# Part of a router's top-2 choice moved into the tail of the feed-forward stage before it

## The edit

The choice is written as a generator, `choices`, that does one operation on VectorE at each step. For 48 of the 64 tiles it is driven from the feed-forward stage's tail, two steps a turn, in its last six turns; for the other 16 it runs at the head of the routing stage. The second choice is taken from the logits, where the first choice's expert is pushed far down, and not from the probabilities. The second gate is the first gate times the exponential of the logits' difference. GpSimd's constants for the search are written in the feed-forward stage's tail. The turned rows have two PSUM banks, and in the tail TensorE turns a group before it routes the one ahead of it. The constant `STEEP` becomes 2^62.

```diff
+BY_DVE = 3 * TILES // 4
-def skewed(eng, steps, unroll, head, stages):
+def skewed(eng, steps, unroll, head, stages, at_end=None, late=None):
...
-        at(i, None)
+        at(i, None, at_end or stages)
+        if late:
+            late(i - steps)
...
+        def choices(v, t, done, logits_ready):
...
+            def link(ins):
+                count[0] += 1
+                ins.then_inc(done, 1)
+                v.wait_ge(done, count[0])
...
+            of, largest = logits, top
+            for which in (first_is, second_is):
+                link(v.tensor_reduce(largest[:, t], of[:, t, :], AX.X, ALU.max))
+                yield
+                link(v.tensor_tensor(both_are[:, t, :], of[:, t, :], over_experts(largest[:, t]), ALU.is_equal))
+                yield
+                link(v.tensor_tensor(both_are[:, t, :], both_are[:, t, :], by_weight, ALU.mult))
+                yield
+                link(v.tensor_reduce(weight[:, t], both_are[:, t, :], AX.X, ALU.max))
+                yield
+                link(v.tensor_tensor(which[:, t, :], both_are[:, t, :], over_experts(weight[:, t]), ALU.is_equal))
+                if which is first_is:
+                    yield
+                    link(v.scalar_tensor_tensor(out=below[:, t, :], in0=first_is[:, t, :], scalar=NEVER, in1=logits[:, t, :],
+                                                op0=ALU.mult, op1=ALU.add))
+                    of, largest = below, second
+            yield
+            v.tensor_tensor(both_are[:, t, :], first_is[:, t, :], second_is[:, t, :], ALU.add)
+            v.tensor_tensor(below[:, t, :], logits[:, t, :], over_experts(top[:, t]), ALU.subtract)
+            link(v.tensor_tensor(apart[:, t], second[:, t], top[:, t], ALU.subtract))
...
+            pX = [pst("m_pX0"), pst("m_pX1")]
...
+                def late(i):
+                    if i == 0:
+                        constants()
+                        bases(1, EXPERTS)
+                    elif i < 8:
+                        search_tables(2 * (i - 1), 2 * i)
+                skewed8(g_, [(0, residual_bias), (8, add_x), (11, keep)], late=late)
...
+                picks = choices(v, slice(0, BY_DVE), s_pick_v, s_lg)
+
+                def pick(g, m):
+                    if g >= GROUPS - 6:
+                        next(picks, None)
+                        next(picks, None)
...
+                        at_end=[(6, mlp_out), (9, statistics(2, of_x1)), (6, statistics(1, of_at)), (9, moments(2)), (6, moments(1)),
+                                (10, invert(2)), (7, invert(1)), (1, invert(0)), (2, apply0), (8, apply1), (11, apply2), (13, pick),
+                                (13, logit)])
...
-                    need(pe, s_xlT, g, 1)
+                    need(pe, s_xlT, g, 2)
...
-                skewed8(pe, [(5, down), (3, up), (12, route), (2, turn), (11, turn_xl)])
+                skewed8(pe, [(5, down), (3, up), (12, route), (2, turn), (11, turn_xl)],
+                        at_end=[(5, down), (3, up), (11, turn_xl), (12, route), (2, turn)])
...
+                a.activation(pr[:, 0:BY_DVE, :], below[:, 0:BY_DVE, :], ACT.Exp).then_inc(s_exp, 1)
                 a.wait_ge(s_ex, 1)
-                a.activation(pr[:, :, :], gt_[:, :, :], ACT.Exp).then_inc(s_exp, 1)
+                a.activation(pr[:, BY_DVE:TILES, :], below[:, BY_DVE:TILES, :], ACT.Exp).then_inc(s_exp, 1)
+                a.activation(e2[:, :], apart[:, :], ACT.Exp).then_inc(s_exp, 1)
...
+                for _ in choices(v, slice(BY_DVE, TILES), s_picked, None):
+                    pass
+                v.sem_inc(s_ex, 1)
+                v.wait_ge(s_exp, 2)
                 link(v.tensor_reduce(sm[:, :], pr[:, :, :], AX.X, ALU.add))
...
+                v.reciprocal(m1[:, :], sm[:, :]).then_inc(s_v, 1)
+                chain[0] += 1
+                link(v.tensor_tensor(chosen[:, :, :], pr[:, :, :], both_are[:, :, :], ALU.mult))
+                link(v.tensor_tensor(gates[:, :, :], chosen[:, :, :], over_experts(m1[:, :]), ALU.mult))
```

More of the change, by code:

```diff
@@ L55, with over_experts @@
 ROWLEN = D + 2
-STEEP = 2.0 ** 100
+STEEP = 2.0 ** 62
 FAR = 65536.0
+LOW = 7
+COARSE, FINE = 10, 4
+ROUNDS = COARSE + FINE
+UNIT = [1.0] * COARSE + [2.0 ** -LOW] * FINE
+SPAN = [5.0 ** (COARSE - 1 - i) for i in range(COARSE)] + [5.0 ** (FINE - 1 - i) * 2.0 ** -LOW for i in range(FINE)]
+START_OF = [(SPAN[i], 2 * SPAN[i], UNIT[i] / 2 - 3 * SPAN[i], UNIT[i] / 2 - 4 * SPAN[i]) for i in range(ROUNDS)]
+NEVER = -3.0e38
+BY_DVE = 3 * TILES // 4
+def over_experts(ap):
+    return ap.unsqueeze(2).broadcast_to([P, ap.shape[-1], EXPERTS])
 def need(eng, sem, t, back=0):
@@ L75, in need_apart, with at @@
         eng.sem_inc(carrier[0], 1)
-def skewed(eng, steps, unroll, head, stages):
-    def at(i, which):
+def skewed(eng, steps, unroll, head, stages, at_end=None, late=None):
+    def at(i, which, stages=stages):
         for lag, stage in stages:
@@ L170, in build, with taken @@
         state = sb("s_state", [P, SEQS, INNER])
+        picked = state[:, :, :].rearrange("p (f s) c -> p f (s c)", f=4).rearrange("p f (t e) -> p f t e", e=EXPERTS)
+        first_is, second_is, both_are, below = (picked[:, f] for f in range(4))
+        spare_room = cv[:, :, :, :].rearrange("p a m c -> p (a m c)")
+        room = [0]
+        def taken(width):
+            room[0] += width
+            return spare_room[:, room[0] - width:room[0]]
+        top, second, weight, apart = (taken(TILES) for _ in range(4))
+        same_e, before = taken(P), taken(P)
+        starts, moves = (taken(4 * ROUNDS).rearrange("p (r o) -> p r o", o=4) for _ in range(2))
+        rev, enough, base = taken(EXPERTS), taken(4), taken(1)
+        same_half = sb("c_same_half", [P, P], F16)
         FRONT = 4
@@ L1135, in _ @@
                         v.tensor_tensor(mine, decayed[:, :], pS[:, INNER:2 * INNER], ALU.add).then_inc(s_done, 1)
+        def choices(v, t, done, logits_ready):
+            n = t.stop - t.start
+            by_weight = rev[:, :].unsqueeze(1).broadcast_to([P, n, EXPERTS])
+            count = [0]
+            def link(ins):
+                count[0] += 1
+                ins.then_inc(done, 1)
+                v.wait_ge(done, count[0])
+            if logits_ready is not None:
+                need(v, logits_ready, t.stop // 2 - 1)
+                v.wait_ge(s_rev, 1)
+            of, largest = logits, top
[18 more added lines that the diff above has]
+            link(v.tensor_tensor(apart[:, t], second[:, t], top[:, t], ALU.subtract))
+        s_rev = nc.alloc_semaphore(name="rev_made")
         with ExitStack() as st:
@@ L1161, in build @@
             xlT = sbt("m_xlT", [P, NB, N])
-            pT, pX, pM0, pM1, pL = (pst("m_" + n) for n in ("pT", "pX", "pM0", "pM1", "pL"))
+            pT, pM0, pM1, pL = (pst("m_" + n) for n in ("pT", "pM0", "pM1", "pL"))
+            pX = [pst("m_pX0"), pst("m_pX1")]
             pM = [pM0, pM1]
@@ L1170, in build @@
             s_ph2 = sem("m_ph2")
+            s_pick, s_pick_v = sem("m_pick"), sem("m_pick_v")
             s_extra2 = sem("m_extra2")
@@ L1177, in build, with skewed8 @@
             block = st.enter_context(nc.Block())
-            def skewed8(eng, stages):
-                skewed(eng, GROUPS, 8, 16, stages)
+            def skewed8(eng, stages, at_end=None, late=None):
+                skewed(eng, GROUPS, 8, 16, stages, at_end, late)
             @block.sync
@@ L1211, in keep, with tell, told_all, constants @@
                     g_.tensor_copy(rows[:, bass.ds(G * g, G), 0:D], xl[:, m % NB]).then_inc(s_keep, 1)
-                skewed8(g_, [(0, residual_bias), (8, add_x), (11, keep)])
+                told = [0]
+                def tell(ins):
+                    told[0] += 1
+                    ins.then_inc(s_pick, 1)
+                def told_all():
+                    g_.wait_ge(s_pick, told[0])
+                def constants():
+                    tell(g_.memset(same_e[:, :], 1.0))
+                    tell(g_.memset(base[:, :], -1.0))
+                    g_.iota(rev[:, :], [[-1, EXPERTS]], base=EXPERTS, channel_multiplier=0,
+                            allow_small_or_imprecise_dtypes=True).then_inc(s_rev, 1)
+                    g_.memset(enough[:, 0:2], float(CAP))
+                    g_.memset(enough[:, 2:4], float(2 * CAP - TOKENS))
+                    told_all()
+                    se = same_e[:, :].rearrange("p (e c) -> p e c", c=16)
+                    for b_, s_, m_ in ((0, -16, 1), (15, 16, -1)):
+                        tell(g_.affine_select(out=se, in_=se, compare_op=ALU.is_ge, fill=0.0, base=b_, pattern=[[s_, EXPERTS], [0, 16]],
+                                              channel_multiplier=m_))
+                        told_all()
+                    g_.affine_select(out=before[:, :], in_=same_e[:, :], compare_op=ALU.is_ge, fill=0.0, base=-1,
+                                     pattern=[[1, P]], channel_multiplier=-1)
```

(55 more changed lines are left out.)

## The program it belongs to

```python
x = x + _layernorm(attn(_layernorm(x)))       # mixer and feed-forward block
xl = _layernorm(x).reshape(8192, 128)
probs = softmax(xl @ Wr + br)                 # 8 experts
gates, ids = top_k(probs, 2)
# by expert, the choices in descending order of gate; the first cap = 1229 are kept
order = lexsort((-gates.reshape(-1), ids.reshape(-1)))
...
y = sum over kept choices of gate * (silu(xl @ W1[e] + b1[e]) @ W2[e] + b2[e])
x = x + _layernorm(y)
```

## The kernel as it stood

| | before |
|---|---|
| median of 3 runs | 878.65 us |
| profiled execution | 879.82 us |
| its span | 878.1 us |
| TensorE matmul busy | 710.7 us (81%) |
| VectorE busy | 606.9 us (69%) |
| ScalarE busy | 490.8 us (56%) |
| GpSimd busy | 442.8 us (50%) |

### Profiler output for the unedited kernel

How to read it: one execution, slowest core, us unless ns; L and a number is a source line. 1 busy time by engine, 2 the same in 40 slices (tenths; PEclk the granted TensorE clock), 3 DMA queues, 4 the chain that set the end, 5 groups by cost and what they waited for, 6 DMA issues and landing times. The chain is left out here.

```text
span 878.1 us, 14619 instructions
## 1 busy us (share of the span) xinstructions
PE 710.7 (81%) x3872; PEld 493.1 (56%) x3872; DVE 606.9 (69%) x2161; ACT 490.8 (56%) x1207; POOL 442.8 (50%) x576
## 2 busy tenths in 40 slices
PE   7657999999999997899999721046698888888994
PEld 3425677777777775798989720023354444444442
DVE  7957999999999993799999868897111211121067
ACT  4864666676667675687877415434243432334157
POOL 7612767667667664234433350000757777777500
PEclk8867999999999999999999855555699998999998
DMA  9930000000000001500000004000322212221196
GB/s 219 388 129 14 1 1 1 2 1 1 2 1 1 1 1 34 159 1 2 3 1 1 1 0 196 0 0 2 99 64 72 74 50 74 73 75 50 41 352 219
DMA packets 50414, 52.92 MB, mean 60 GB/s; under 512 B 7576, under 2 KB 39624, under 8 KB 50080
## 3 DMA queue, kind: packets, MB, share of 16 engines
q1 hardware_dynamic: 44496, 41.62, 14.6%
q0 software_dynamic: 5120, 10.37, 4.4%
q10 hardware_dynamic: 720, 0.05, 0.1%
HBM read 28.04 MB, written 24.18 MB: 59 GB/s over the span
## 5 line engine op out<-in xcount | busy, mean ns | idle before, releaser
L890 DVE SCALAR_TENSOR_TENSOR s_cv<-s_pU,tap_w,s_cv 128x256 f32<-128x256 f32 x372 | 153.4, 476 | 12.4 <-ACT s_cv L821 12.0
L1871 POOL DMA_INDIRECT arena<-token_rows,token_of x80 | 81.4, 1017 | 112.3 <-issue 111.7
L1992 DVE TENSOR_TENSOR arena<-e_pB,e_gate 128x384 f32<-128x384 f32 (+2 forms) x24 | 14.5, 603 | 123.9 <-PE e_pB L1916 123.9
L1879 POOL DMA_INDIRECT choice_rows<-arena,choice_of x80 | 79.7, 996 | 32.7 <-issue 22.6
L1943 ACT ACTIVATE e_h<-e_pH,e_bcols 128x384 f32<-128x384 f32 (+2 forms) x96 | 58.7, 616 | 65.6 <-PE e_pH L1900 63.1
L1900 PE MATMUL e_pH<-e_xgT,e_w 128*128 128x384 f32 (+2 forms) x192 | 83.4, 584 | 0.0
L689 POOL TENSOR_TENSOR s_xa<-s_xt,arena 128x512 f32<-128x512 f32 x32 | 34.5, 1077 | 88.3 <-ACT s_xt L839 88.3
L821 ACT ACTIVATE s_cv<-s_pU,tap_b,tap_w 128x256 f32<-128x256 f32 x124 | 63.7, 561 | 23.4 <-PE s_pU L723 23.0
L723 PE MATMUL s_pU<-arena,w_in 128*128 128x262 f32 x248 | 69.3, 403 | 7.7 <-DVE s_cv L890 3.4
L1908 PE MATMUL e_pO<-e_h,e_w 128*128 128x384 f32 (+2 forms) x192 | 72.7, 522 | 0.4 <-ACT e_oT L1950 0.4
L1372 PE MATMUL m_pM<-w_m,m_h 128*128 128x128 f32 x512 | 62.5, 275 | 0.1
(11 more groups left out here) (305 smaller groups left out, 1874.3 us busy)
## 6 DMA issues: line engine op xcount, KB each, us to landing
choice_rows<-zrow SPq DMA_DIRECT2D x16, 512.0 KB, 7.7
arena<-choice_rows SPq DMA_DIRECT2D x28, 256.0 KB, 5.3
token_rows<-arena SPq DMA_DIRECT2D x8, 520.0 KB, 5.8
n_x<-in_L_attn_x_dram SPq DMA_DIRECT2D x8, 512.0 KB, 7.6
arena<-in_L_attn_x_dram SPq DMA_DIRECT2D x8, 512.0 KB, 4.8
e_w<-in_L_ffn_W_dram SPq DMA_DIRECT2D x16, 256.0 KB, 3.2
out_dram<-arena SPq DMA_DIRECT2D x14, 256.0 KB, 4.2
decay_rows<-arena SPq DMA_DIRECT2D x2, 1024.0 KB, 4.8
```

Source lines behind the costliest of these rows:

```text
L890: v.scalar_tensor_tensor(out=by_tile(cv[:, p % 2, m, :]), in0=columns(m)[:, :, tap:tap + P], scalar=tap_w[:, m, tap:tap + 1], in1=by_tile( ...
L1871: g.indirect_dma_start(xg[:, n % RING, i, :], None, table, bass.IndirectOffsetOnAxis(ap=token_of[:, c:c + 1], axis=0), bounds_check=TOKENS ...
L1879: g.indirect_dma_start(choice, bass.IndirectOffsetOnAxis(ap=choice_of[:, c:c + 1], axis=0), yo[:, n % RING, i, :], None, bounds_check=2 * ...
```

## A guess before measuring

VectorE was taken to bound both sides of the seam between feed-forward and routing stages, TensorE the inner loop. The terms, -5.7 + 1.6 + 0.9 = -3.2 us, gave 875.4 us, range 871.5 to 878.6.

## Timing with the edit

The edit saved 0.51% of the run time.

The changed kernel takes 874.26 us (median of 7 runs, 872.77 to 875.84); beside it the kernel before took 878.36 us. The ratio is 0.9949, with a 95% interval of 0.9935 to 0.9962: 4.1 us, or 0.51%, faster.

A forecast was written before the change was run, and what follows sets the result against it.

The forecast's parts named there:

- 5.7 less at the head: Routing stage's head: VectorE's chain over 16 tiles instead of 64 takes 7.3 instead of 13.0 us, 5.7 us saved.
- 1.6 more for the picks: Feed-forward tail: fourteen operations, about 7.5 us of VectorE work against roughly 6 us of room, about 1.6 us more.
- 0.9 more for GpSimd's constants in the tail: Tail: GpSimd's addition slips, VectorE's statistics stall some 3 us, waits for TensorE absorb two thirds, another 0.9 us.
- two banks and picks share the idle time of VectorE: Tail's end: VectorE idles 1.84 us before the last logits, room that second bank and picks could share.
- its own main term: Routing stage's head: the shorter VectorE chain, 7.3 instead of 13.0 us, saves 5.7 us.

The follow-up runs named there:

- all constants late: Changed kernel with GpSimd's search constants written at the routing stage's head again, picks and two banks kept: 878.78 us, ratio 0.9985 (0.9965 to 1.0005).

## Afterwards

### Why the prediction was right, and where its terms were off

The kernel became 4.1 us faster. The main cause is that the chain at the routing stage's head, on which everything behind it waits, got shorter by 5.88 us (13.03 to 7.15 us from its first pass to the copy of the gates), while the feed-forward stage's tail got longer by only 1.96 us (31.82 to 33.78 us from the feed-forward sum of group 27 to the last logits). The switch between the stages gave another 0.30 us, and the way from the copy to the last index took 0.10 more. That is 4.12 us on one trace of each kernel. Undoing the parts confirms it. From group 27's sum to the last index, with the picks (the operations of the choice that moved into the tail) back at the head, one PSUM bank and TensorE's old order, the kernel took 129.70 us; with the picks alone moved into the tail it took 126.21, and the changed kernel takes 126.04. The kernel before took 130.16.

The prediction was a gain of 3.2 us: 5.7 less at the head, 1.6 more for the picks and 0.9 more for GpSimd's constants in the tail. It gave 0.56 to a change within 0.5% and 0.37 to a gain beyond; the measured 0.51%, with an interval of 0.38 to 0.65, lies on that line. Term by term:

- It took 5.7 us off the head, by passes of 0.29 us over 128 columns where they took 0.69 over 512. The trace shows 0.29 us for these passes, and 5.88 us for the head. It is the width that counts: with all 64 tiles picked by the new chain at the head, the head still took 12.72 us, so the new chain and the vanished wait for GpSimd give 0.31 us and the 48 tiles' move 5.57.
- It put 1.6 us on the tail for the picks, as 7.5 us of work against about 6 us of room. From the last feed-forward sum to the last logits the tail grew by 1.51 us: VectorE went from 10.30 us busy in 16.51 to 17.18 in 18.02. The term held; the work was 6.88 us, and 0.84 of 6.21 us of room stayed idle, two small errors that cancel.
- It let two banks and picks share the idle time of VectorE, without a term for the bank. This held. Without picks, two banks with TensorE's new order took 2.49 us off the end of the tail (from the last feed-forward sum to the last logits, 16.76 to 14.27), with picks 0.71 (18.97 to 18.26). The two draw on the same idle time, so their gains do not add. Counted to the last index, the move of the picks is worth 3.49 us with one bank and 1.60 with two; bank and order are worth 2.06 us without picks and 0.17 with them.
- It had no term for what the new order costs. The four turns ahead of the last feed-forward sum took 15.50 to 15.52 us in all kernels with two banks and the new order, and 15.06 to 15.07 in all others. 0.42 of these 0.45 us lie in one wait of VectorE for TensorE's product (1.31 us instead of 0.89 with one bank). Whether the order or the bank does it was not tried.
- It put 0.9 us on the tail for GpSimd's constants, from a stall of 3 us of which two thirds are absorbed. The mechanism held, the size did not. In the tail the constants took 4.1 us (481.37 to 485.43), not nearly 6: the seven selects took 2.27 us where they had taken 3.01 at the head. VectorE stalled for 1.46 us, and all of it was absorbed: with the constants moved back to the head the same four turns took 15.52 us, with them in the tail 15.52, and in the first case VectorE waited 1.50 us for TensorE instead. So the tail's sum of 2.5 us came near the measured 1.96 partly by luck: 0.9 us that were not there stood for 0.45 us that nobody had counted.
- It gave no gain to the constants' new place, and there it missed a condition of its own main term. With the 5.7 us gone from the head, the gates' copies come so early that they would meet GpSimd's small writes of the search's tables. With the constants back at the head the four copies took 2.69 us instead of 0.82, and the whole way to the last index 2.50 us longer. In the kernel before, the last write (the row below) ends at 525.46 us and the copies begin at 527.57, so the collision was not there to be seen. Small writes that nobody waits for, added to the changed kernel, lengthened the copies to 2.17 us and the way to the last index by 1.40; with only the tables' writes back in the tail the copies took 0.82 again. So the cost is the collision, not a wait.

```profile
525.36 0.10 POOL L1509 MEMSET r_moves<- 128x2 f32 x1
```

Some things stay open. The two profiled spans differ by 5.0 us, not 4.12; the rest lies in stages whose code is the same but for the constant `STEEP`, and is of the size by which one execution differs from the next. One part goes the other way: behind the last index the experts' first gather begins 2.59 us later, where it was 2.21 before. All kernels with picks in the tail have 2.59 to 2.61 there, and the others 2.19 to 2.21. Why is open. So is why the switch of stages takes 1.45 us before and 1.47 with all constants late, and 1.15 in the others. And in two kernels the median says more than the way to the last index. With the constants back at the head it lies 4.5 us above the changed kernel's, where the way is 2.50 us longer. With only the new chain and the constants' place kept, it fell by 2.60 us (ratio 0.9968, 0.9945 to 0.9991) where the way shows 0.46. The times alone would give these two a larger share of the gain; what divides it here are the stretches of one trace each.

### What to carry to other kernels

A chain of dependent passes between two stages is worth splitting by width: the part whose inputs are early goes into the waits of the stage before, and what stays runs as many passes, each over fewer columns (0.29 us instead of 0.69 here). Count the room first, busy time against the length of that stretch, since two changes that feed on the same idle time (here a second bank and early passes) do not add their gains. And when work is brought forward, look at what it now lies beside: the same GpSimd writes were free 2 us ahead of the copies and cost 1.9 us beside them.

### What the runs showed of the hardware

A run of small GpSimd writes held a VectorE copy until the run had ended. A 128x128 f32 copy from SBUF to SBUF took 0.27 us alone, and up to 2.25 us beside writes of one or two columns, issued every 0.03 us or so; it did not get in between two of them. A reduction and two-input products over 512 columns (0.69, 0.63 and 0.69 us) and the reciprocal (0.55 us) beside such writes kept their times, and only copies were seen to be held.

GpSimd's work on 128x128 masks, which reads, slowed VectorE's two-input passes: beside its selects and cast, passes over 128 columns went from 0.29 to between 0.36 and 0.39 us, and in the kernel before one over 512 columns from 0.69 to 0.82. GpSimd's seven selects on one column took 3.01 us beside passes over 512 columns in the kernel before, 2.56 with the constants back at the shorter head, and 2.27 in the tail; a two-input product over 512 columns beside them kept its 0.63 us.

The Trainium skill, "SBUF — State Buffer", section "Who interferes with whom", says that VectorE and GpSimd share a port pair; that copies can take it in their faster modes, and the other engine then fully blocks; and that an operation with two inputs in SBUF contends only with a GpSimd instruction that reads. The times above agree with this: the copies were held, the two-input products beside writes were not, and two-input passes beside the selects on 128x128 masks were slower. No trace shows the ports themselves, or the mode in which the copies ran.
